# Feed-forward stage: two global maxima through a TensorE product, and a double-buffered, unrolled down projection

### What does this kernel compute?

```python
def _act_fake_quant(x, clip_factor):
    scale = jax.nn.sigmoid(clip_factor) * jnp.max(jnp.abs(x)) / QMAX
    return jnp.clip(_ste_round(x / scale), -QMAX - 1.0, QMAX) * scale
...
xq = _act_fake_quant(x, clip_x[0])
gate = jnp.einsum('bsh,ih->bsi', xq, _weight_fake_quant(w_gate))
up = jnp.einsum('bsh,ih->bsi', xq, _weight_fake_quant(w_up))
h = _act_fake_quant(jax.nn.silu(gate) * up, clip_down[0])
return jnp.einsum('bsi,hi->bsh', h, _weight_fake_quant(w_down))
```

### What was edited?

The reduction over the partitions leaves GpSimd: TensorE multiplies the per-partition maximum, broadcast to 128x128, with the identity, so that each PSUM row holds all 128 maxima, and VectorE takes the maximum of the row. `hq` becomes two buffers, and the down products alternate between the banks `down` and the bank pair `gu0`, which is free in this phase. The loops of the phase are unrolled, and VectorE takes its work in the order clip, scale the next chunk, output of the chunk before, half by half. The function of the stage takes `ident` as a new argument.

```diff
         hmax = sb("hmax", [P, CHUNKS, 2])
         yh = sb("yh", [P, 2, HALF])
         zh = sb("zh", [P, 2, HALF], BF16)
-        hq = sb("hq", [P, 2, HALF], BF16)
+        hq = [sb(f"hq{i}", [P, 2, HALF], BF16) for i in range(2)]
         tmp = sb("ffn_tmp", [P, 2, 2, D])
         fence = sb("ffn_fence", [P, 1])
...
         xmax = sem("ffn_xmax")
         gmax = sem("ffn_gmax")
+        all_max_ps = sem("ffn_all_max_ps")
         stat_set = sem("ffn_stat_set")
         x_scales = sem("ffn_x_scales")
         x_round = sem("ffn_x_round")
...
         block = ctx.enter_context(nc.Block())
         x_chunks = xall[:].rearrange("p (c b) n -> p c (b n)", c=CHUNKS)
-        hq_m = hq[:].rearrange("p a (m s) -> p (a m) s", s=CTOK)
+        hq_m = [k[:].rearrange("p a (m s) -> p (a m) s", s=CTOK) for k in hq]
+        down_of = [[k[:, :] for k in down], [gu[0][:, j, :] for j in range(2)]]
         @block.sync
         def _(sp):
...
         def _(pool):
             g = nc.gpsimd
-            def over_partitions(k):
-                pool.wait_ge(xmax, k + 1)
-                g.partition_all_reduce(stat[:, 10 + k:11 + k], stat[:, 8 + k:9 + k], P, RMAX).then_inc(gmax, 1)
             def hidden(c):
                 for j, m in enumerate(POOL_UNITS):
                     pool.wait_ge(up_copied, c * NPU + (j + 1))
                     g.tensor_tensor(hid[:, c, m * CTOK:(m + 1) * CTOK], pool_gate[:, j, :], pool_up[:, j, :],
                                     ALU.mult).then_inc(pool_hid, 1)
-            over_partitions(0)
             hidden(0)
             with nc.gpsimd.Fori(1, CHUNKS) as c:
                 hidden(c)
-            over_partitions(1)
             for b in range(IMG):
                 pool.wait_ge(scaled, b + 1)
...
             def rounded(c):
                 for k in range(2):
                     act.wait_ge(h_scaled, c * 2 + (k + 1))
-                    if later(c):
+                    if c > 0:
                         act.wait_ge(hq_done, c * 2 + (k - 1))
                     a.activation(zh[:, k, :], yh[:, k, :], ACT.Identity, bias=small[:, 6:7]).then_inc(h_round, 1)
...
             hidden(0, BETWEEN)
             with nc.scalar.Fori(1, CHUNKS) as c:
                 hidden(c)
-            rounded(0)
-            with nc.scalar.Fori(1, CHUNKS) as c:
+            for c in range(CHUNKS):
                 rounded(c)
         @block.vector
...
             def scales(k):
+                dve.wait_ge(all_max_ps, k + 1)
+                v.tensor_reduce(stat[:, 10 + k:11 + k], down[1][:, 0:P], AX.X, ALU.max).then_inc(gmax, 1)
                 dve.wait_ge(gmax, k + 1)
                 v.tensor_scalar(stat[:, 16 + k:17 + k], stat[:, 10 + k:11 + k], sig[:, k:k + 1], 1.0 / QMAX,
                                 ALU.mult, ALU.mult).then_inc(stat_set, 1)
...
                                            scale_x[1][:, m:m + 1], act_gate[:, m % GU, :], ALU.mult,
                                            ALU.mult).then_inc(hid_done, 1)
-            def scale_hidden(c, first=False):
-                for k in range(2):
-                    if not first:
-                        dve.wait_ge(h_round, c * 2 + (k - 1))
-                    v.tensor_scalar(yh[:, k, :], hid[:, c, k * HALF:(k + 1) * HALF], stat[:, 15:16], ROUND,
-                                    ALU.mult, ALU.add).then_inc(h_scaled, 1)
-            def clip_hidden(c):
-                for k in range(2):
-                    dve.wait_ge(h_round, c * 2 + (k + 1))
-                    v.tensor_scalar(hq[:, k, :], zh[:, k, :], -QMAX - 1.0, QMAX, ALU.max, ALU.min).then_inc(hq_done, 1)
-            def output(c, first=False):
-                for j in range(2):
-                    if not first:
-                        dve.wait_ge(out_done, c * 2 + (j - 1))
-                    dve.wait_ge(down_ps, c * 2 + (j + 1))
-                    v.tensor_tensor(tmp[:, j], down[j][:, :].rearrange("p (t d) -> p t d", t=2),
-                                    dcols_h[:].unsqueeze(1).to_broadcast([P, 2, D]), ALU.mult).then_inc(scaled, 1)
+            def scale_hidden(c, k):
+                if c > 0:
+                    dve.wait_ge(h_round, c * 2 + (k - 1))
+                v.tensor_scalar(yh[:, k, :], hid[:, c, k * HALF:(k + 1) * HALF], stat[:, 15:16], ROUND,
+                                ALU.mult, ALU.add).then_inc(h_scaled, 1)
+            def clip_hidden(c, k):
+                dve.wait_ge(h_round, c * 2 + (k + 1))
+                if c >= 2:
+                    dve.wait_ge(down_ps, c * 2 - 2)
+                v.tensor_scalar(hq[c % 2][:, k, :], zh[:, k, :], -QMAX - 1.0, QMAX, ALU.max,
+                                ALU.min).then_inc(hq_done, 1)
+            def output(c, j):
+                dve.wait_ge(down_ps, c * 2 + (j + 1))
+                if c > 0:
+                    dve.wait_ge(out_done, c * 2 + (j - 1))
+                v.tensor_tensor(tmp[:, j], down_of[c % 2][j].rearrange("p (t d) -> p t d", t=2),
+                                dcols_h[:].unsqueeze(1).to_broadcast([P, 2, D]), ALU.mult).then_inc(scaled, 1)
             hidden(0, BETWEEN)
             with nc.vector.Fori(1, CHUNKS) as c:
...
             dve.wait_ge(hmax_done, 2 * CHUNKS)
             v.tensor_reduce(stat[:, 9:10], hmax[:].rearrange("p c a -> p (c a)"), AX.X, ALU.max).then_inc(xmax, 1)
             scales(1)
-            scale_hidden(0, True)
+            for k in range(2):
+                scale_hidden(0, k)
             v.tensor_scalar(dcols_h[:], dcols[:], stat[:, 17:18], None, ALU.mult).then_inc(dcols_set, 1)
             dve.wait_ge(dcols_set, 1)
-            clip_hidden(0)
-            scale_hidden(1)
-            output(0, True)
-            with nc.vector.Fori(1, CHUNKS - 1) as c:
-                clip_hidden(c)
-                scale_hidden(c + 1)
-                output(c)
-            clip_hidden(CHUNKS - 1)
-            output(CHUNKS - 1)
+            for c in range(CHUNKS):
+                for k in range(2):
+                    clip_hidden(c, k)
+                    if c + 1 < CHUNKS:
+                        scale_hidden(c + 1, k)
+                    if c > 0:
+                        output(c - 1, k)
+            for j in range(2):
+                output(CHUNKS - 1, j)
         @block.tensor
         def _(pe):
...
                                       xqT[:, c, kc * CTOK:(kc + 1) * CTOK], start=(kc == 0), stop=(kc == KC - 1))
                     last.then_inc(gu_ps, 1)
-            def output(c, first=False):
+            def output(c):
                 pe.wait_ge(hq_done, c * 2 + 2)
                 for j in range(2):
-                    if not first:
-                        pe.wait_ge(scaled, c * 2 + (j - 1))
+                    if c >= 2:
+                        pe.wait_ge(scaled, c * 2 + (j - 3))
                     for t in range(2):
                         for m in range(MC):
-                            last = mm(down[j][:, t * D:(t + 1) * D],
-                                      hq_m[:, m, (2 * j + t) * P:(2 * j + t + 1) * P], wdT[:, m, :],
+                            last = mm(down_of[c % 2][j][:, t * D:(t + 1) * D],
+                                      hq_m[c % 2][:, m, (2 * j + t) * P:(2 * j + t + 1) * P], wdT[:, m, :],
                                       start=(m == 0), stop=(m == MC - 1))
                     last.then_inc(down_ps, 1)
+            def over_partitions(k):
+                pe.wait_ge(xmax, k + 1)
+                mm(down[1][:, 0:P], stat[:, 8 + k:9 + k].to_broadcast([P, P]), ident[:], start=True,
+                   stop=True).then_inc(all_max_ps, 1)
+            over_partitions(0)
             turn_input(0)
             hidden(0, True)
             with nc.tensor.Fori(1, CHUNKS) as c:
                 hidden(c)
-            output(0, True)
-            with nc.tensor.Fori(1, CHUNKS) as c:
+            over_partitions(1)
+            for c in range(CHUNKS):
                 output(c)
```

More of the change, by code:

```diff
@@ L134, in build @@
                          hall, xall, ident, identb, ones, small, stat, wT, wdT, scale, dcols, sig, xmaxs)
-        gated_feed_forward(nc, hall, xall, identb, small, stat, wT, wdT, scale, dcols, sig, xmaxs, out)
+        gated_feed_forward(nc, hall, xall, ident, identb, small, stat, wT, wdT, scale, dcols, sig, xmaxs, out)
 def per_image_layers(nc, x, scharr, w0, b0, wp0, bp0, wt, w1, b1, wp1, bp1, pm, clip_x, clip_d, wg, wu, wd,
@@ L1266, in _, with gated_feed_forward @@
             run_steps(nc.tensor, step, 2, 1)
-def gated_feed_forward(nc, hres, xall, identb, small, stat, wT, wdT, scale, dcols, sig, xmaxs, out):
+def gated_feed_forward(nc, hres, xall, ident, identb, small, stat, wT, wdT, scale, dcols, sig, xmaxs, out):
     with ExitStack() as ctx:
```

### What does the profiler show before the change?

One profiled execution on the slowest core, in us unless ns is written; L12 is line 12 of the kernel. 1 busy time (PEld: TensorE's weight loads), 2 busy tenths in 40 slices (PEclk: granted clock), 3 DMA queues, 4 the chain that ended last, 5 costly groups with the idle time before them and its releaser, 6 DMA issues. The chain is left out here.

```text
span 565.9 us, 9691 instructions
## 1 busy us (share of the span) xinstructions
PE 444.9 (79%) x3640; PEld 297.5 (53%) x3640; DVE 396.9 (70%) x736; ACT 242.6 (43%) x326; POOL 79.8 (14%) x126
## 2 busy tenths in 40 slices
PE   0768599789999999999999999969858555197254
PEld 0253255556677577576667757747546433142133
DVE  5765706849887996997988799587752742589563
ACT  1023072173474447347347445624734031187431
POOL 6001001011020111111102011110100100034033
PEclk9978589899999999999999999979989857589577
DMA  8714014045034214404504211240400400000022
GB/s 248 222 40 130 2 46 123 1 117 156 14 96 127 63 39 131 113 1 117 165 0 113 61 52 52 63 114 1 115 3 1 111 3 1 0 1 0 0 74 74
DMA packets 42453, 39.47 MB, mean 70 GB/s; under 512 B 5385, under 2 KB 41657, under 8 KB 42425
## 3 DMA queue, kind: packets, MB, share of 16 engines
q1 hardware_dynamic: 42424, 39.09, 24.7%
HBM read 11.36 MB, written 2.10 MB: 24 GB/s over the span
## 5 line engine op out<-in xcount | busy, mean ns | idle before, releaser
L641 DVE TENSOR_REDUCE negm<-score 128x4 f32<-128x1024 f32 x64 | 75.7, 1218 | 18.8 <-PE score L1032 18.1
L853 ACT ACTIVATE pt<-score 128x1024 f32<-128x1024 f32 x64 | 62.0, 1026 | 13.8 <-PE score L1062 13.1
L971 PE MATMUL heads_out<-gpad,band 128*128 128x512 f32 x96 | 52.4, 666 | 18.4 <-DMA halo<-gpad 16.9
L997 PE MATMUL bank<-xt,wqkv 128*128 128x256 f32 x256 | 63.2, 397 | 1.6 <-ACT xt L824 1.6
L997 PEld LDWEIGHTS bank<-xt,wqkv 128*128 128x128 f32 x256 | 48.3, 196 | 15.0 <-issue 7.7
L1032 PE MATMUL score<-ks,qs 96*128 96x256 bf16 x256 | 40.3, 297 | 10.1 <-ACT qp L862 4.1
L468 POOL TENSOR_TENSOR hb<-h,bproj 128x512 f32<-128x512 f32 x16 | 20.3, 1271 | 191.4 <-DVE h L685 132.4
L1062 PE MATMUL score<-qs,ks 99*128 99x256 bf16 x256 | 36.7, 282 | 6.7 <-DMA qs<-mt 5.1
L858 ACT ACTIVATE kp<-kp,small 128x1024 f32<-128x1024 f32 x16 | 18.4, 1148 | 53.2 <-DVE kp L656 53.2
L836 ACT ACTIVATE qkf<-bank,bqk 128x256 f32<-128x256 f32 x64 | 26.7, 467 | 30.8 <-PE bank L997 30.8
L1032 PEld LDWEIGHTS score<-ks,qs 96*128 96x128 bf16 x256 | 23.9, 104 | 26.1 <-DVE negm L641 7.4
(11 more groups left out here) (162 smaller groups left out, 819.1 us busy)
## 6 DMA issues: line engine op xcount, KB each, us to landing
qs<-parts SPq DMA_DIRECT2D x96, 128.0 KB, 2.4
ks<-parts SPq DMA_DIRECT2D x96, 128.0 KB, 2.4
xin<-in_x SPq DMA_DIRECT2D x8, 768.0 KB, 4.9
out_h<-hall SPq DMA_DIRECT2D x8, 256.0 KB, 2.1
wqkv<-in_L_attn_w_qkv SPq DMA_DIRECT2D x1, 768.0 KB, 4.8
wqkv<-in_L_attn_W_qkv SPq DMA_DIRECT2D x1, 768.0 KB, 6.3
kp<-in_L_ffn_w_down SPq DMA_DIRECT2D x1, 704.0 KB, 7.9
pt<-in_L_ffn_w_gate SPq DMA_DIRECT2D x1, 640.0 KB, 6.9
```

Source lines behind the costliest of these rows:

```text
L641: v.tensor_reduce(negm[0][:, t, n:n + 4], score[g % 2][:, :, :].rearrange("p a (b s) -> p (a b) s", b=2), AX.X, ALU.max, negate=True).then ...
L853: a.activation(pt[:, g % 4].rearrange("p h t s -> p h (t s)"), score[g % 2][:, :, :], ACT.Exp).then_inc(exp_done, 1)
L971: last = mm(edges[:, o, :], band[:, o, dx, :], gpad[:, :, dx:dx + D], start=(dx == 0), stop=(dx == 2))
L997: last = mm(dst[:, c * S:(c + 1) * S], wqkv[L][:, kc, col:col + P], xt[:, kc, :], start=(kc == 0), stop=(kc == KC - 1))
```

### What were the times without the change?

| | |
|---|---|
| Time, 3 runs | 566.9 us median (565.52 to 569.22) |
| Profiled execution: its time, its span | 567.65 us, 565.9 us |
| Busy: PE, DVE, ACT, POOL | 79%, 70%, 43%, 14% of the span |
| First global maximum known on every partition | at 488.8 us |
| Gate and up products | 493.4 to 520.8 us |
| Second global maximum known on every partition | at 528.5 us |
| Down products, first to last | 533.75 to 561.0 us |
| One float32 128x128 product from 440 us on (L959) | 376 ns mean |
| Granted TensorE clock, 541.9 to 549.3 us | 0.77 of full speed |

### Did it help?

New time over old: 0.9645, so faster.

The kernel after took 547.22 us in the median of 4 runs (545.4 to 550.91), the kernel before 568.06 us beside it (565.52 to 569.77). The ratio is 0.9645, with a 95% interval of 0.958 to 0.971: about 20 us, or 3.5%, faster. The profiled execution took 547.22 us, its span is 545.4 us.

What follows compares the result with a forecast made beforehand. The prediction took the stage as latency-bound, with both halves acting on the chain that ends last. Savings of 4.9 + 2.6 + 6.2 = 13.7 us took 566.9 to 553.2 us; it predicted 553.5 us, range 549 to 558 us.

Steps and rivals of the forecast that it cites:

- The maxima: At both global maxima: replacing GpSimd's reduction by a 1.3 us TensorE and VectorE path saves about 4.9 and 2.6 us.
- The down phase: First down product to end: TensorE and VectorE overlap, VectorE sets a 6.3 us period instead of 7.40, about 6 us less.
- the lower limit of the period: Down phase: if additions hinder the clips less, TensorE's 4.46 us is the limit and the kernel ends near 549 us.
- The contention between VectorE and GpSimd: Down phase: GpSimd's addition stretches a clip by about 1 us; in the new order each clip meets one, 2 x 1.5 us.
- The strongest way to be slower: Down phase: VectorE blocks on ScalarE and TensorE, period over 9.5 us, maxima save only 3: about 570 us; slower chance 0.01.

### Why was the prediction wrong: the right direction, and the overlap undervalued?

The prediction was 553.5 us with a range of 549 to 558 us; the kernel took 547.2 us. The direction and the places were right. The sum was 13.7 us; the changed stage gave 17.6 us and the whole measurement about 20 us. Nearly all of the stage's 3.9 us more lie in the down phase.

- **The maxima.** The forecast was 4.9 and 2.6 us; measured were 5.07 and 2.69 us, and with the new maxima alone the stage shrank by 8.1 us. One float32 product (0.80 us, recorded as two) and a row maximum of 0.29 us replaced a GpSimd reduction whose cost was not its 0.38 us of busy time: at the first maximum it started 6.0 us after VectorE had begun the maximum, at the second 5.9 us after GpSimd's last multiplication.
- **The down phase, the step that failed.** The forecast was that four chunks with a period of 6.3 us, set by VectorE, would save about 6 us. The phase went from 32.15 to 22.13 us, that is 10.0 us. The period with all of VectorE's work and the contention in it was 6.02 us (2 x 3.01 us), near the forecast. But the saving was mis-sized twice. (How it came to 6 us is not written out; three periods of 6.3 us in place of the 22.95 us before would give 4.1 us.) First, only one of the three steps costs VectorE a full period: its second clips of successive chunks end 3.99, 6.02 and 4.55 us apart, since the first chunk has no outputs of an earlier one and the last has no following scale. So the four groups of products started only 14.57 us apart in all (22.95 us before), 4.86 us per step and not 6.3 us. Second, the forecast kept TensorE's 4.46 us for a chunk's products, even as the lower limit of the period. With the engines overlapped they took 2.79 us (5.28 us in the first chunk). From the last group's start to the end it was 7.56 us instead of 9.20 us; there GpSimd, adding without a pause from 535.86 us on, is as late as the last output to within 0.05 us.
- **TensorE's clock, part of the cause.** In the kernel before TensorE was idle for 2.9 us ahead of each chunk and was granted 0.77 of its speed in a period, that is, it ran part of it at 1.2 and part at 2.4 GHz. Filler products in those gaps, in the kernel before, brought the granted clock to 1.00, the products from 4.46 to 2.79 us and the phase from 32.15 to 26.06 us. Of these 6.1 us, 4.9 us came behind the first chunk; the other 1.2 us come from first products that were faster with no filler ahead of them. So, taken in this order, about half of the 10.0 us can be had by the clock alone, and 3.9 us (26.06 to 22.13 us) need the overlap. The split depends on the order: once the engines overlap, the clock is worth little. Fillers that brought also the first chunk to 2.79 us took the phase from 22.13 to 21.92 us, and with the additions on VectorE, where two of four groups ran slower (4.58 and 4.46 us), the phase took 21.68 us, and 21.39 and 21.45 us with all four at 2.79 us.
- **Which part of the change does it.** The second operand buffer and VectorE's new order are both needed. Without the second buffer the phase took 28.99 us, with VectorE's old order 31.48 us; with fillers that hold the clock these were 26.34 and 27.07 us, no better than the 26.06 us of the kernel before with fillers. The third part, four output banks instead of two, did nothing: 22.15 us without it.
- **The contention between VectorE and GpSimd** was forecast at about 1 us for each half, on the clips. It was there in that size, but the scale paid it (2.02 instead of 1.01 us); with the additions moved to VectorE the scale took 1.02 us and half a chunk 2.73 us instead of 3.01 us.
- **The draw.** The two first profiles also differ by 2.9 us ahead of the first maximum, where the code is the same. Of that 2.2 us lie behind the last image's bias addition, and there one group of eight float32 products took 3.75 us in the kernel before and 1.97 us in the kernel after, at half and at full clock. In fifteen profiles with this code, with either form of the maxima, the stretch ended anywhere between 477.0 and 484.2 us. Where GpSimd makes the maxima the mean is 481.0 us, where TensorE does 482.1 us, which gives no sign that the change speeds this stretch up. With the 2.9 us taken out, 17.6 us off 566.9 us would have been 549.3 us, at the lower edge of the range: that the kernel came out 1.8 us under the range and not at its edge would then be chance. Measured again, though, the ratio was 0.9642, that is about 20 us once more, and why the whole time gained some 2 us more than the stage stays open.
- **The strongest way to be slower**, a period over 9.5 us because VectorE blocks on two engines in turn, did not happen: VectorE ran without a gap between 529 and 536 us.

The main cause of the outcome is thus that TensorE and VectorE now work at the same time in the down phase (10.0 us of the stage's 17.6 us), for which the second buffer and the new order are both needed; about half of it could also be had by raising TensorE's clock alone. The rest is that the two global maxima no longer wait for GpSimd (7.8 us).

### What carries over to other kernels?

When two engines work in turn, TensorE's duration in the profile is the duration at the clock that its idle gaps leave it; overlapping the two shortens the work as well as the wait, so cost it at the duration that rows at full clock show. A quick test is a few products that nobody reads in the gaps: here they were worth 5 to 6 us of 32 without touching the algorithm. For a maximum over the partitions that everything waits for, a product with the identity and a row maximum took 1.4 us where GpSimd's reduction had cost 4 to 6.5 us, and where a stretch of unchanged code moves by several us from run to run, compare the changed stage in the profiles as well as the total.

### What did the runs show of the hardware that was not expected?

- GpSimd's reduction over the partitions, busy for 0.38 us, started 5.8 to 6.3 us after GpSimd's last multiplication at the second maximum of five kernels, and 5.8 to 6.2 us after VectorE's first instruction of the phase at the first (7.6 to 8.0 us after GpSimd's previous instruction). The start of one behind another was 0.29 us after that one's. Its idle time is put down to "issue".
- TensorE's 24 products of 256 columns took 2.79 us at full clock, 5.3 us at half and 4.46 us in a phase with 2.7 to 2.9 us of idle time ahead of each group. The gap ahead of a group does not decide alone: with the additions on VectorE, the third chunk's products behind 2.66 us of idle time took 4.46 us; the same products behind the same 2.66 us took 2.79 us when fillers ahead of the phase had brought the first chunk to full clock, and in another kernel products behind 3.23 us took 2.79 us. What decides between them was not tried.
- Beside a GpSimd addition of 1.3 to 1.5 us, VectorE's float32 scale took 2.02 instead of 1.01 us, and its bfloat16 clip 1.35 instead of 0.56 us in the one-buffer kernel with fillers (a pair of clips 2.08 us in the kernel before); the multiplication that reads PSUM stayed at 0.68 us.
